# Expert products in three passes over high and low parts, with the expert weights split during attention and kept in DRAM

### Which function is being tuned?

```python
x = _layernorm(x + _L0_attn_ref(x, slope_rate, w_qkv, w_gate, w_out, rms_weight))
x = _layernorm(x + _L0_xattn_ref(x, ctx_512, ctx_512, Wc, bc))
x = _layernorm(x + _L0_ffn_ref(x, Wg, w1, w3, w2))
...
def _L0_ffn_ref(hidden_states, Wg, w1, w3, w2):   # HIDDEN 256, INTER 704, 8 experts, TOP_K 2
    probs = jax.nn.softmax(x @ Wg.T, axis=-1)
    topk_vals, topk_idx = jax.lax.top_k(probs, TOP_K)
    topk_vals = topk_vals / jnp.sum(topk_vals, axis=-1, keepdims=True)
    combine = combine.at[jnp.arange(T)[:, None], topk_idx].add(topk_vals)
    for e in range(NUM_EXPERTS):
        h = jax.nn.silu(x @ w1[e].T) * (x @ w3[e].T)
        out = out + combine[:, e:e + 1] * (h @ w2[e].T)
```

### Which lines change?

The expert weights of all three matrices are laid out per expert as one block of 4,352 columns (wf). During attention each step loads a quarter of one expert's block (1,088 columns), ScalarE makes the high part, VectorE the low part, and SyncE stores both to DRAM (wf_hi, wf_lo). After attention, both parts of three experts are loaded, and the other five as places come free, now after an expert's second product. In the expert stage, both products are three fp32r passes: high by low, low by high, high by high. The tile's rows and the hidden values are split by a copy on ScalarE and a subtraction on VectorE. The hidden tile is padded to 768 columns. x_rows, the keys, the cross weights and the zeroing are issued where they stood, behind the loads of the last pair, and these now end with the store of the last chunk. The scaled output weights are now written straight to their high part, and the scaling moves to the end of the pair. The second gather waits for the first sum, because its buffer is shared.

```diff
 E, INTER = 8, 704
 ITILES = -(-INTER // P)
 HB = INTER // 2
-ITAIL = INTER - (ITILES - 1) * P
-SLOTS = 4
+SLOTS = 3
...
+            return splits.enter_context(nc.sbuf_tensor(name, [P, PART], dt))
+        wf_raw = [split_sb(f"wf_raw{i}") for i in range(2)]
...
+        wf_hi = nc.dram_tensor("wf_hi", (E, P, WF), F32, kind="Internal").ap()
+        wf_lo = nc.dram_tensor("wf_lo", (E, P, WF), F32, kind="Internal").ap()
...
-        rs3 = sb("rs3", [P, TT])
-        w13 = sb("w13", [P, SLOTS, KT, 2 * INTER])
...
+        st3, mv3, rs3 = st1, mv1, rs1
+        w_h = sb("w_h", [P, SLOTS, WF], F32R)
+        w_l = sb("w_l", [P, SLOTS, WF], F32R)
...
-            def load_pair(i, first):
-                if not first:
-                    sp.wait_ge(s_wasp[0], i)
-                sp.dma_start(wa_raw[0][:, :, :, :], d["wa"][2 * i]).then_inc(s_wa[0], 16)
-                if not first:
-                    sp.wait_ge(s_wvsp, i)
+            def load_wa(i, a):
+                sp.dma_start(wa_raw[a][:, :, :, :], d["wa"][2 * i + a]).then_inc(s_wa[a], 16)
+            def load_wv(i):
                 sp.dma_start(wv_raw[:, :, :, :], d["wv"][i]).then_inc(s_wv, 16)
-                if not first:
-                    sp.wait_ge(s_wosp, i)
+            def load_wo(i):
                 sp.dma_start(wo_raw[:, :, :], d["wo"][i]).then_inc(s_wo, 16)
-                if not first:
-                    sp.wait_ge(s_wasp[1], i)
-                sp.dma_start(wa_raw[1][:, :, :, :], d["wa"][2 * i + 1]).then_inc(s_wa[1], 16)
+            def load_chunk(i, s):
+                sp.dma_start(wf_raw[s % 2][:, :], d["wf"][i][:, s * PART:(s + 1) * PART]).then_inc(s_wf[s % 2], 16)
+            def store_chunk(i, s):
+                cols = slice(s * PART, (s + 1) * PART)
+                sp.wait_ge(s_wfh, 4 * i + s + 1)
+                sp.dma_start(wf_hi[i][:, cols], wf_h[s % 2][:, :].bitcast(F32)).then_inc(s_sth[s % 2], 16)
+                sp.wait_ge(s_wfl, 4 * i + s + 1)
+                sp.dma_start(wf_lo[i][:, cols], wf_l[s % 2][:, :].bitcast(F32)).then_inc(s_stl[s % 2], 16)
+            def pair_loads(i, next1, next2):
+                store_chunk(i, 0)
+                load_chunk(i, 2)
+                if next1:
+                    sp.wait_ge(s_wasp[1], i + 1)
+                    load_wa(i + 1, 1)
+                store_chunk(i, 1)
+                load_chunk(i, 3)
+                store_chunk(i, 2)
+                if next1:
+                    load_chunk(i + 1, 0)
+                if next2:
+                    sp.wait_ge(s_wasp[0], i + 2)
+                    load_wa(i + 2, 0)
+                    sp.wait_ge(s_wvsp, i + 2)
+                    load_wv(i + 2)
+                if next1:
+                    sp.wait_ge(s_wosp, i + 1)
+                    load_wo(i + 1)
+                store_chunk(i, 3)
+                if next1:
+                    load_chunk(i + 1, 1)
             sp.dma_start(slope[:, :], d["slope"].to_broadcast([P, H])).then_inc(s_slope, 16)
             for c in range(2):
...
             sp.dma_start(rms_w[:, :], d["rms"]).then_inc(s_small, 16)
             for hh in range(2):
                 sp.dma_start(ctx_rows[hh * SEQ:(hh + 1) * SEQ, :, :],
                              d["ctx"].rearrange("(b t) d -> t b d", t=SEQ)).then_inc(s_cl, 16)
-            with sp.Fori(1, PAIRS) as i:
-                load_pair(i, False)
+            load_chunk(0, 0)
+            load_chunk(0, 1)
+            sp.wait_ge(s_wasp[0], 1)
+            load_wa(1, 0)
+            sp.wait_ge(s_wvsp, 1)
+            load_wv(1)
+            pair_loads(0, True, True)
+            with sp.Fori(1, PAIRS - 2) as i:
+                pair_loads(i, True, True)
+            pair_loads(PAIRS - 2, True, False)
+            pair_loads(PAIRS - 1, False, False)
             sp.dma_start(x_rows[:, :, :], d["x"].rearrange("(t p) n -> p t n", p=P)).then_inc(s_xr, 16)
             sp.wait_ge(s_kz, 1)
             for r in range(NR):
...
                 sp.dma_start(rows.rearrange("(p t) n -> p t n", p=P),
                              zero[:, None, :].to_broadcast([P, E * TT, HID])).then_inc(s_xz, 16)
-            def load_w13(e):
-                sp.dma_start(w13[:, e % SLOTS, :, :], d["w13"][e]).then_inc(s_w13, 16)
-                sp.wait_ge(s_w13, 16 * (e + 1))
-            def load_w2(e):
-                sp.dma_start(w2[:, e, 0:ITILES - 1, :], d["w2a"][e]).then_inc(s_w2, 16)
-                sp.dma_start(w2[0:ITAIL, e, ITILES - 1, :], d["w2b"][e]).then_inc(s_w2, 16)
+            def load_expert(e):
+                for w, of in ((w_h, wf_hi), (w_l, wf_lo)):
+                    sp.dma_start(w[:, e % SLOTS, :].bitcast(F32), of[e]).then_inc(s_ew, 16)
+                sp.wait_ge(s_ew, 32 * (e + 1))
+            for b in range(2):
+                sp.wait_ge(s_sth[b], 16 * 2 * E)
+                sp.wait_ge(s_stl[b], 16 * 2 * E)
             sp.wait_ge(s_pms, 1)
             for b in range(2):
                 sp.wait_ge(s_y[b], 2 * PAIRS)
-            for e in range(E):
-                if e < SLOTS:
-                    load_w13(e)
-                load_w2(e)
-                sp.wait_ge(s_w2, 32 * (e + 1))
+            for e in range(SLOTS):
+                load_expert(e)
             sp.wait_ge(s_tab, 1)
             for e in range(SLOTS, E):
                 free = sp.value_load(free_at[0:1, e - SLOTS:e - SLOTS + 1], min_val=1, max_val=MAX_TILES + 1)
-                sp.wait_ge(s_h[1], free)
-                load_w13(e)
+                sp.wait_ge(s_yd, free)
+                load_expert(e)
             for t0, t1 in ((0, TT // 2), (TT // 2, TT - 2), (TT - 2, TT)):
                 sp.wait_ge(s_x3, t1)
                 sp.dma_start(d["out"].rearrange("(t p) n -> p t n", p=P)[:, t0:t1, :],
...
                 act.wait_ge(s_pg, n + 1)
                 nc.scalar.activation(tg[par][:, :], ps_g[:, :], ACT.Tanh, scale=0.5).then_inc(s_g, 1)
+                act.wait_ge(s_wf[par], 16 * (2 * it + s // 2 + 1))
+                if not (first and s < 2):
+                    act.wait_ge(s_sth[par], 16 * (2 * it + s // 2))
+                    act.wait_ge(s_wfl, n - 1)
...
                 if t:
                     act.wait_ge(s_tt, i + 2)
                     if later(i, 1):
-                        act.wait_ge(s_h[1], i + 1)
-                    nc.scalar.activation(xtT[nxt][:, :, :].rearrange("p k t -> p (k t)"), ps_x1[:, 0:HID], ACT.Copy
-                                         ).then_inc(s_tT, 1)
+                        act.wait_ge(s_h[1], i)
+                    nc.scalar.activation(xt_h[nxt][:, :, :].rearrange("p k t -> p (k t)"), ps_x1[:, 0:HID], ACT.Copy
+                                         ).then_inc(s_tH, 1)
                 if y:
                     act.wait_ge(s_yr, i)
                     act.dma_start(y_sorted[bass.ds(r_y, P), :], y_rows[nxt][:, :]).then_inc(s_yst[nxt], 16)
                 if h:
                     act.wait_ge(s_ht, i + 1)
                     if later(i, 2):
-                        act.wait_ge(s_yd, i - 1)
-                    nc.scalar.activation(hidT[par][:, 0:4, :].rearrange("p k t -> p (k t)"), ps_s[:, :], ACT.Copy
-                                         ).then_inc(s_hT[0], 1)
+                        act.wait_ge(s_yd, i)
+                    nc.scalar.activation(hidT_h[par][:, 0:4, :].rearrange("p k t -> p (k t)"), ps_s[:, :], ACT.Copy
+                                         ).then_inc(s_hTh[0], 1)
+                    nc.scalar.activation(hidT_h[par][:, 4:6, :].rearrange("p k t -> p (k t)"), ps_o[:, 0:2 * P],
+                                         ACT.Copy).then_inc(s_hTh[1], 1)
             expert_steps(act, expert_stage)
...
             stored(stores_all, 3)
             for t in range(TT):
+                pool.wait_ge(s_c1, t + 1)
                 gather(1, t)
             for half in range(2):
...
             split_v(0, 3)
             split_x(1, 4)
             dve.wait_ge(s_small, 16)
+            nc.vector.tensor_scalar(rms_w[:, :], rms_w[:, :], 0.5, None, ALU.mult).then_inc(s_half, 1)
+            dve.wait_ge(s_half, 1)
...
                     gate(n - 1, (s - 1) % 4)
                 if s < 2 and not first:
                     add_out(it - 1, s)
+                if not (first and s == 0):
+                    chunk_low((s - 1) % 4, last_it, first and s < 3)
+            def chunk_low(s, it, early):
+                dve.wait_ge(s_wfh, 4 * it + s + 1)
+                if not early:
+                    dve.wait_ge(s_stl[s % 2], 16 * (2 * it + s // 2))
+                nc.vector.tensor_tensor(wf_l[s % 2][:, :], wf_raw[s % 2][:, :], wf_h[s % 2][:, :],
+                                        ALU.subtract).then_inc(s_wfl, 1)
             def scale_out(it):
...
                 for a in range(2):
                     r = rms_w[:, 2 * it + a:2 * it + a + 1] if isinstance(it, int) \
                         else rms_w[:, bass.ds(2 * it + a, 1)]
```

(159 more changed lines are left out.)

12 lines of the change are left out of this document (5 added, 7 removed).

### What does the profiler show before the change?

One profiled execution on the slowest core, in us unless ns is written; L12 is line 12 of the kernel. 1 busy time (PEld: TensorE's weight loads), 2 busy tenths in 40 slices (PEclk: granted clock), 3 DMA queues, 4 the chain that ended last, 5 costly groups with the idle time before them and its releaser, 6 DMA issues. The chain is left out here.

```text
span 613.9 us, 10096 instructions
## 1 busy us (share of the span) xinstructions
PE 551.6 (90%) x3330; PEld 452.4 (74%) x3331; DVE 275.2 (45%) x589; ACT 201.3 (33%) x577; POOL 126.5 (21%) x177
## 2 busy tenths in 40 slices
PE   4699999999999999999987989778999999999940
PEld 4598989899898989989875767565766767767630
DVE  7535363634536454463547887451221222212236
ACT  2245243343424334343307776202221212222100
POOL 6321020211212021121132254640000000000074
PEclk9799999999999999999988999968999999999985
DMA  7102020110202001058999556510313313011033
GB/s 189 44 0 86 2 85 0 39 46 0 85 0 85 0 22 63 0 142 244 348 349 313 189 180 209 187 54 18 121 33 121 128 34 120 26 34 36 27 103 120
DMA packets 41496, 59.58 MB, mean 97 GB/s; under 512 B 9216, under 2 KB 33792, under 8 KB 40448
## 3 DMA queue, kind: packets, MB, share of 16 engines
q1 hardware_dynamic: 34032, 49.71, 25.2%
q10 hardware_dynamic: 5904, 5.38, 2.8%
q0 software_dynamic: 1536, 4.20, 2.1%
HBM read 36.72 MB, written 22.54 MB: 97 GB/s over the span
## 5 line engine op out<-in xcount | busy, mean ns | idle before, releaser
L1288 PE MATMUL ps_qkgv<-w,xtT 128*128 x320 | 99.9, 466 | 1.3 <-issue 0.7
L585 POOL TENSOR_TENSOR sq_acc<-sq_acc,o_sq 128x512 f32<-128x512 f32 x32 | 47.2, 1475 | 242.9 <-ACT o_sq L420 236.5
L1288 PEld LDWEIGHTS ps_qkgv<-w,xtT 128*128 128x128 f32 x320 | 60.1, 193 | 32.3 <-issue 3.3
L1057 PE MATMUL ps_qkgv<-xh,w_l 128*128 128x512 f32 x192 | 65.7, 423 | 11.7 <-DVE w_l L700 11.7
L1005 DVE TENSOR_TENSOR hid<-act_h,ps_qkgv 128x352 f32<-128x352 f32 x40 | 20.8, 521 | 89.6 <-ACT act_h L518 89.6
L1057 PE MATMUL ps_qkgv<-xl,w_h 128*128 128x512 f32 x192 | 60.3, 396 | 0.0
L1307 PE MATMUL ps_y<-w,hidT 128*128 x240 | 59.1, 388 | 1.1 <-DVE hidT L1018 1.1
L1057 PE MATMUL ps_qkgv<-xh,w_h 128*128 128x512 f32 x192 | 59.7, 392 | 0.0
L727 DVE TENSOR_TENSOR pT<-ps_s,decay 128x512 f32<-128x512 f32 x32 | 22.1, 690 | 71.2 <-PE ps_s L1080 71.2
L1307 PEld LDWEIGHTS ps_y<-w,hidT 128*128 128x128 f32 x240 | 42.4, 189 | 12.4 <-issue 8.0
L1057 PEld LDWEIGHTS ps_qkgv<-xh,w_h 128*128 128x128 f32 x192 | 36.3, 189 | 8.4
(11 more groups left out here) (203 smaller groups left out, 1003.6 us busy)
## 6 DMA issues: line engine op xcount, KB each, us to landing
w<-in_w SPq DMA_DIRECT2D x8, 1408.0 KB, 6.1
x_sorted<-zero SPq DMA_DIRECT2D x1, 8192.0 KB, 26.1
y_sorted<-zero SPq DMA_DIRECT2D x1, 8192.0 KB, 51.0
w_raw<-in_wa SPq DMA_DIRECT2D x16, 384.0 KB, 3.7
w<-in_w2a SPq DMA_DIRECT2D x8, 640.0 KB
xt_rows<-x_sorted ACTq DMA_DIRECT2D x21, 128.0 KB, 2.1
y_sorted<-y_rows ACTq DMA_DIRECT2D x20, 128.0 KB
wv_raw<-in_wv SPq DMA_DIRECT2D x8, 256.0 KB, 2.9
```

The source lines that it names most:

```text
L585: nc.gpsimd.tensor_tensor(half, half, o_sq[s % 2][:, :], ALU.add).then_inc(s_sqa, 1)
L1057: ins = mm(bank[:, :], w[:, k, which, :], x[:, k, toks], start=(i == 0), stop=(i == len(passes) - 1))
L1288: ins = mm(sc_all[:, 2 * c + g, 0:HB], xtT[par][:, k, :], w13[:, bass.ds(at, 1), k, col:col + HB].rearrange("p a n -> p (a n)"), start=(k ...
```

### How fast was the old version?

| what | value |
|---|---|
| median of three executions | 615.44 us |
| the three executions, the profiled one among them | 615.25, 615.44, 615.5 us |
| span of the profile | 613.9 us |
| TensorE busy | 551.6 us (90%) |
| VectorE, ScalarE, GpSimd busy | 275.2, 201.3, 126.5 us |
| TensorE busy in 110 to 190 us (attention), granted clock | 78.72 of 80 us, 1.00 |
| VectorE, ScalarE busy in 110 to 190 us | 39.17, 30.28 us |
| DMA in 110 to 190 us | share 0.10, 33 GB/s |
| TensorE busy in 440 to 560 us (experts), granted clock | 120.0 of 120 us, 1.00 |
| VectorE, ScalarE busy in 440 to 470 us | 6.74, 5.99 us of 30 |
| DMA in 270 to 350 us | share 0.87, 276 GB/s |
| x_rows load issued | 265.21 us |
| w_l (128x768), DVE | 959 ns |
| go_h (128x512), ACT | 623 ns |
| probabilities by values (L1218) of two successive blocks in the cross stage, starts | 367.42 and 374.99 us |

### What did the forecast say?

The prediction took TensorE to bound the expert stage and summed 615.4 - 37 + 22 + 7 + 9 = 616.4, stated as 617 us, 8 times in 10 between 598 and 640.

### Faster or slower?

The edit cost 4.9% of the run time.

| | before | after |
|---|---|---|
| median (lowest to highest) of 4 executions | 615.47 us (615.25 to 615.56) | 645.8 us (644.21 to 648.67) |
| time of the profiled execution | | 644.89 us |
| span of the profile | 613.9 us | 642.8 us |
| last attend of attention starts (L1091 before, L1185 after) | 307.74 | 319.39 |
| first matmul after it starts | 308.63 | 341.83 |

The ratio is 1.0488, with a 95% interval of 1.0462 to 1.0514. The predicted time was 617 us, in a range of 598 to 640. The table cuts the 28.9 us by which the span grew: TensorE reaches the experts 33.9 us later, the expert stage takes 170.7 us instead of 176.05, so only 5.4 us come back, and the gathers at the end take 22.8 us instead of 22.4. An attend is the product of the masked scores with the values; bc is a row of biases that the cross stage adds.

The account below looks back on a forecast made before the run.

Parts of the forecast that it names:

- The gain of 37 us: Expert stage: shorter fp32r products on TensorE save 1.85 us a tile, 37 us over 20 tiles.
- The cross loads behind the last chunk: End of attention: x_rows, keys and cross weights issued behind the last chunk's store leave 22 us exposed.
- The zeroing in front of the first scatter: Before the cross stage: zeroing, 51 us long, ends at about 387, first scatter due at about 373; costs 7 us.
- Attention: Attention steps: added ScalarE copy and VectorE subtraction, value split late by some 1 us a pair, with clock 9 us.
- The way to the other side: Whole kernel: attention absorbs chunks, zeroing hidden, 17 us wait for cross weights, about 597 us; faster by over 0.2% given 0.41.

### Why was the prediction wrong?

The forecast was 617 us, the sum of a gain of 37 us in the expert stage and of three costs, 22, 7 and 9 us. The measured time is 645.8 us. The main cause of the miss is the gain: the costs ahead of the expert stage were 33.9 us in place of the 38 foreseen, but of the 37 us only 5.4 arrived (176.05 to 170.7 us). The main cause of the slowdown itself is the chunk work in attention with the loads that stand behind it: with it left out, and the weights read straight from the input, the kernel took 607.33 us.

**The gain of 37 us lost 20 to a wait that I had not looked for.** I priced the products and never asked what else the change does in the expert stage. It cuts the places for experts from four to three, moves w2 among what is reloaded, and doubles the bytes with high and low parts, so a reload grew from 1,408 KB to 4,352 KB. It is issued just when a tile is finished, and the load of the rows of the tile after next, 128 KB on ScalarE's queue, comes some 2 us behind it. That load took 11 to 12 us to land in five of the 21 cases, where it took 2.0 to 2.2 us before, and TensorE stopped each time; after three of the stops the granted clock fell to 0.50, that is 1.2 GHz, for most of the product that followed, and it took 3.5 to 3.9 us from start to end, against 2.46 and 2.49 after the other two. The five tiles took 55.8 us, where five undisturbed ones take some 36. With the five reloads cut to 8 columns, the stage took 150.3 us and the program 624.7 us, and the tile's load landed in 1.9 to 2.4 us. So the reloads are the cause of the 20 us.

How they hold the small load back is in the trace's record of DMA packets. These are SyncE's queue (q1) and ScalarE's (q10, whose 5.38 MB are its 41 transfers of 128 KB) in the kernel after: packets, MB and share of the 16 engines, first from 484.2 to 486 us, while the reload issued at 479.25 and 479.62 runs, then from 492 to 493.4 us:

```profile
q1 hardware_dynamic: 44, 0.77, 99.0%
q10 hardware_dynamic: 44, 0.05, 7.0%
```
```profile
q10 hardware_dynamic: 370, 0.33, 68.2%
q1 hardware_dynamic: 12, 0.00, 0.5%
```

While both queues have work, they move equally many packets, but a packet of the reload carries 17,408 bytes and one of the tile's rows 1,024. ScalarE's queue holds the store of a finished tile as well, 128 KB issued at 479.94, ahead of the load at 481.82; the store landed after 10.1 us, and most of what stood behind it moved only when the reload was through. So the rows themselves were late, not just the word that they had come. The Trainium skill, in DMA: Bandwidth & Descriptors, Queues, rings and completion order, says that each DMA engine takes turns, packet by packet, between the queues with work. This trace agrees, with 44 packets of either queue in the same 1.8 us. The same section says that a completion's semaphore write waits for every earlier write of that DMA engine, across its queues. No run here shows whether this added to the delay.

With the same bytes sent in pieces of 544 KB, at most two in flight, the stage took 153.0 us and the program 632.58, and the tile's load landed after 6.0 us at most. That run left less in front of the load, in packets of 4,352 bytes, and moved a reload in 19.5 us at 268 GB/s instead of 12.3 us at 390. Which of the three saved the load, it does not tell; issuing the tile's load ahead of the reload was not tried.

**The gain was also mis-sized by 11 us.** Undisturbed, the form gives 25.8 us (176.05 to 150.3), some 1.3 us a tile where I said 1.85. One tile before, then one after: first product, the turn of the next rows, second product, transposes:

```profile
442.13 4.90 PE L1288 MATMUL ps_qkgv<-w,xtT 128*128 x16
446.87 0.38 PE L1168 MATMUL ps_y<-ident,xt_rows 128*128 128x128 f32 x2
447.09 2.95 PE L1307 MATMUL ps_y<-w,hidT 128*128 x12
449.97 0.66 PE L1320 MATMUL ps_s<-ident,hid 128*128 128x128 f32 x4
```
```profile
472.76 0.58 PE L1383 MATMUL ps_qkgv<-w_l,xt_h 128*128 x2
...
476.69 0.39 PE L1262 MATMUL ps_y<-ident,xt_rows 128*128 128x128 f32 x2
476.83 0.96 PE L1402 MATMUL ps_y<-w_l,hidT_h 128*128 x6
...
479.06 0.60 PE L1414 MATMUL ps_s<-ident,hid 128*128 128x128 f32 x4
```

I took the old products by the length of their groups, 4.90 and 2.95 us, which reaches into the group that follows; from start to next start they are 4.74 and 2.89 us. The new ones took 3.93 and 2.23 us from start to next start instead of 3.85 and 2.16. The rest, the transposes and the issue ahead of the first product, grew from 0.92 to 1.09 us on average. I mixed lengths for the old with distances for the new.

**The cross loads behind the last chunk: right in mechanism, and in the sum.** The loads that the cross stage needs were put behind the store of attention's last chunk, and I said 22 us, as 3.5 to that store, 17 of issuing and 2 of landing. TensorE waited 21.4 us for bc, the last of them, 22.4 us after the start of the last attend. These are 5.5 us to the store, 13.0 to the issue of bc and 3.9 to its landing: three sizes that are off and cancel, so that the sum is near by luck. With these loads issued during attention the wait was gone and the program took 630.01 us; only 13.9 us of it reached the experts, since the first scatter then waited 8.8 us for the zeroing. The clock after the long wait cost little: TensorE's first twelve instructions took 4.60 us where they took 2.75 before.

**The zeroing in front of the first scatter: the mechanism exists, but this kernel just misses it.** I said 7 us, with the first scatter at 373 us and the zeroing's end at 387. The zeroing landed at 339.12 + 50.5 = 389.6 and the first scatter was issued at 392.31, with no wait. The 373 is 22 us on top of 351 for the old kernel's scatter, but its trace has it at 359.4, and the 11.65 us by which attention itself ends later were left out of the sum; 359.4 + 11.65 + 21.4 gives 392.5. The wait came, 8.8 us long, as soon as the cross loads were issued early.

**Attention: the net was near, by two errors that cancel.** I said 9 us with the clock; the last attend starts 11.65 us later. The value split that comes late by some 1 us a pair is there (9.7 us in seven waits of TensorE for it, so 1.4 us each). But the chunk work costs 17.2 us, from the run without it, and 5.5 of them are hidden by other edits of the change: that run reaches the last attend 5.5 us before the kernel before. One of these edits, the one that puts the scaling of the output weights at the end of the pair, takes 858 ns operations out of the way of the mask of scores, and the seven waits for the masked scores, 4.4 us in all before, are gone in that run. That this edit alone does it was not tried, and the order of the loads changed with it. Of the 17.2 us, 12.1 are in TensorE's waits (14.1 us with the chunk work, 2.0 without); some 5 us are not in any wait that the trace names and stay open.

**The way to the other side** that I named, 597 us with the chunks absorbed in attention, the zeroing hidden and 17 us of waiting for the cross weights, had the zeroing right; attention did not absorb the chunks, and the wait was 21.4 us. The two repairs together, the reloads in pieces and the cross loads early, were not tried; if their gains of 13.2 and 15.8 us added up, the kernel would take an estimated 617 us, no less than before.

### What carries over to other kernels?

When a change makes a stage's products shorter by making its weights larger, list every transfer that the stage depends on, with its size and with what runs on the DMA engines at the same time, on other queues too: the small load that must land in one tile's time is the one that breaks. Here handing over the bulk load in smaller pieces with few in flight took its five stops away. When work is added to an engine that issues in order, look at what stands behind the last piece, since here 21 us went to loads that could have been issued long before. And price old and new by the same measure, from start to start.

### What did the runs show of the hardware that I had not expected?

A load of 128 KB on ScalarE's queue, issued about 2 us after 4.4 MB on SyncE's queue, landed after 11 to 12 us instead of 2.1; with at most 1.1 MB in flight ahead of it, in smaller packets, it took 6.0 us at most. While both queues had work they moved the same number of packets, 44 each from 484.2 to 486 us, which was 0.77 MB for the one and 0.05 MB for the other. After idle times of 1.78, 2.08 and 2.52 us of TensorE before a turn, the next product ran at 1.2 GHz (3.77 us at 518.81), after idle times of 1.51 and 2.17 us at full clock (2.46 us at 494.10); so the length of the idle time alone did not decide it. The granted clock over 503 to 541 us was 0.91. The 16 issues of the keys took 14.78 us in the kernel before and 10.97 us in the kernel after, for the same transfers.
